# Two-layer gated block with quantized feed-forward: weight preparation merged into the main program

**Trace summary.** How to read it: one execution, slowest core, us unless ns; L and a number is a source line. 1 busy time by engine, 2 the same in 40 slices (tenths; PEclk the granted TensorE clock), 3 DMA queues, 4 the chain that set the end, 5 groups by cost and what they waited for, 6 DMA issues and landing times.

```text
span 889.7 us, 16562 instructions
## 1 busy us (share of the span) xinstructions
PE 731.1 (82%) x5075; PEld 506.9 (57%) x5090; DVE 709.8 (80%) x1228; ACT 487.5 (55%) x936; POOL 446.9 (50%) x328
## 2 busy tenths in 40 slices
PE   0133799999999999878999999999999888878786
PEld 0122778787887877655555666555566432443344
DVE  6864688788888877877989888898887648888985
ACT  1223444444444543324777777777777765555653
POOL 4514565666566654653454554445542015556553
PEclk9965899999999999987999999999999855898999
DMA  7017200000000000000000000000000000001011
GB/s 248 0 54 231 71 1 1 1 1 0 0 0 0 0 1 2 1 0 1 3 2 2 1 1 1 1 1 1 1 1 2 1 1 0 25 24 35 24 36 48
DMA packets 17724, 18.35 MB, mean 21 GB/s; under 512 B 1683, under 2 KB 16916, under 8 KB 17685
## 3 DMA queue, kind: packets, MB, share of 16 engines
q1 hardware_dynamic: 17104, 17.66, 6.2%
q10 hardware_dynamic: 580, 0.20, 0.1%
HBM read 13.39 MB, written 4.19 MB: 20 GB/s over the span
## 4 chain that ended last, share of the span: by engine, by line
PE 46%; DVE 21%; issue 12%; ACT 8%; POOL 4%; DVEq 1%; DMA 1%; POOLq 0%; ACTq 0%; SPq 0%
PE ps_o L626 8%; PE a_ps_t L663 6%; PE a_ps_m L681 6%; DVE maxima L1446 5%; PE a_ps_pv L717 4%; PE a_ps_s L702 3%; DVE f_ps_small L1527 3%; PE ps_gu L597 3%; DVE yscale L1290 2%; PE ps_gu L599 2%; PE ps_gu L598 2%; DVE f_hcode L1543 2%; PE a_ps_pv L725 1%; ACT yn L891 1%; PE f_ps_h L797 1%
## 5 line engine op out<-in xcount | busy, mean ns | idle before, releaser
L1446 DVE TENSOR_REDUCE maxima<-a_ps_m 128x2 f32<-128x512 f32 x256 | 166.3, 686 | 36.8 <-PE a_ps_m L681 36.0
L976 ACT ACTIVATE probs<-a_ps_s 128x512 f32<-128x512 f32 x256 | 149.5, 602 | 44.1 <-PE a_ps_s L702 42.0
L681 PE MATMUL a_ps_m<-stack_t 64*128 64x256 f32 x512 | 107.2, 327 | 17.8 <-DVE maxima L1446 14.6
L681 PEld LDWEIGHTS a_ps_m<-stack_t 64*128 64x128 f32 x512 | 67.9, 187 | 76.1 <-DVE maxima L1446 49.5
L626 PE MATMUL ps_o<-w2t,hqt 128*128 128x256 f32 (+1 forms) x384 | 99.1, 393 | 4.6 <-ACT hqt L912 4.6
L702 PE MATMUL a_ps_s<-stack_t 64*128 64x256 f32 x512 | 100.2, 315 | 3.0 <-DMA stack_t<-neg_max_t 1.9
L1163 POOL TENSOR_TENSOR stack<-roped,stack 128x512 f32<-128x512 f32 x32 | 42.9, 1340 | 116.4 <-DVE stack L1436 114.9
L597 PE MATMUL ps_gu<-w1h,yth 128*128 128x352 f32 x256 | 87.8, 343 | 12.4 <-DVE h L1322 12.4
L717 PE MATMUL a_ps_pv<-probs,v_aug 128*32 128x256 f32 x1024 | 85.3, 406 | 3.0 <-ACT probs L976 2.7
L663 PE MATMUL a_ps_t<-idf,stack 128*128 128x128 f32 x512 | 76.5, 292 | 9.3 <-POOL stack L1163 4.9
L967 ACT CAST stack_t<-a_ps_t 128x512 fp32r<-128x512 f32 x128 | 70.8, 588 | 24.1 <-PE a_ps_t L663 23.2
(11 more groups left out here) (152 smaller groups left out, 1595.3 us busy)
## 6 DMA issues: line engine op xcount, KB each, us to landing
xres<-in_x SPq DMA_DIRECT2D x16, 256.0 KB, 3.2
ctx<-in_ctx SPq DMA_DIRECT2D x16, 256.0 KB, 3.9
out_x<-f_y SPq DMA_DIRECT2D x16, 256.0 KB, 2.1
w_raw<-in_w_gate_up SPq DMA_DIRECT2D x1, 1408.0 KB, 10.6
w_raw<-in_w_fc SPq DMA_DIRECT2D x1, 1024.0 KB, 6.0
w_raw<-in_w_proj SPq DMA_DIRECT2D x1, 1024.0 KB, 12.6
w_raw<-in_w_down SPq DMA_DIRECT2D x1, 704.0 KB, 11.3
stack_t<-neg_max_t SPq DMA_DIRECT2D x32, 8.0 KB
```

The source lines that it names most:

```text
L681: ins = nc.tensor.matmul(a_ps_m[:, half, n, :], a_stack_t[b.par][rows, 0, pair, c * P:(c + 1) * P], a_stack_t[b.par][rows, 1, pair, :], st ...
L976: nc.scalar.activation(a_probs[:, u % 8], a_ps_s[:, u % 2], ACT.Exp).then_inc(a_exp, 1)
L1446: nc.vector.tensor_reduce(a_maxima[:, b.par, c, 4 * quad + half:4 * quad + half + 3:2], a_ps_m[:, half], X, ALU.max).then_inc(a_v_max, 1)
```

**Old kernel.**

| what | us |
|---|---|
| median of 3 runs | 894.05 (893.45 to 894.39) |
| the profiled execution | 891.98 |
| its span in the profile | 889.7 |

**Task.**

```python
x = x + tanh(g_xattn[0]) * decayed_sum(layernorm(x), ctx, ctx)            # r = 0.9*r + k*v; q*r
x = x + tanh(g_ffn[0]) * fp4_ffn(layernorm(x), w_gate, w_up, w_down)      # silu(gate) * up, width 704
x = x + tanh(g_xattn[1]) * attention(layernorm(x), ctx, ctx, heads=16)    # rope, alibi, softmax
x = x + tanh(g_ffn[1]) * bfp_ffn(layernorm(x), w_fc, b_fc, w_proj, b_proj) # gelu, width 1024

def fp4_quant_dequant(w):      # blocks of 16 along the last dim
    scale = maximum(max(abs(wb)) / 6, 1e-12)
    return nearest_fp4(wb / scale) * scale
def block_quant(w, m_bits=3):  # blocks of 32 along the last dim
    scale = exp2(floor(log2(max(abs(wb)))) - m_bits)
    return round(wb / scale) * scale
```

**Modification.**

`build_setup` is gone, and one block of engine programs is left. SyncE loads gate/up first, in two parts (8 and 3 row blocks), between the rows of batches 0 and 1. VectorE, ScalarE and TensorE prepare gate/up between the input work of the first four batches. ScalarE now makes the rounding magnitude (`Abs` with a scale), and three `scalar_tensor_tensor` passes on VectorE replace the former steps after the block scaling. w_down is prepared within the first batch of layer 0, w_fc and w_proj within the last two batches of attention, with GpSimd rounding as before. The bias rows are split over 10 partitions instead of on one, and the ones and bias operands of the bias matmul have 128 rows, all but three zero. Several tiles of attention and of the last stage lie at other places in SBUF.

```diff
-        bias3 = sb("bias3", [3, I1 + D], BF16)
-        ones3 = sb("ones3", [3, P], BF16)
+        bias3 = sb("bias3", [P, I1 + D], BF16)
+        ones3 = sb("ones3", [P, P], BF16)
...
-        build_setup(nc, load, g_xattn, g_ffn, w_gate_up, w_down, w_fc, b_fc, w_proj, b_proj, ident,
-                    decay, gates, idf, idb, w_fc_t, w_proj_t, bias3, ones3, neg_half,
-                    w1h, w1l, w2t, dec)
-        build_main(nc, load, loaded, out_v, rope_cos, rope_sin, alibi, xres, ctx, gates, idf, idb, neg_half,
...
-def build_setup(nc, load, g_xattn, g_ffn, w_gate_up, w_down, w_fc, b_fc, w_proj, b_proj, ident,
...
+V_W = ["amax", "scale", "rinv", "times", "up", "codes", "dequant"]
+W_PARTS = (("w1a", 8 * D), ("w1b", 2 * I0 // P * D - 8 * D), ("w2", C * I0))
+WA, WB, W2 = range(3)
+NQ = (I1 + D) // P
...
+        lasting, right = right, ExitStack()
+        w_raw, w_mag, w_codes, w_amax, w_rinv = {}, {}, {}, {}, {}
+        for part in (W2, WA, WB):
+            name, width = W_PARTS[part]
+            w_raw[part] = high(name + "_raw", [P, width], F32)
+            w_mag[part] = high(name + "_mag", [P, width], BF16)
+            w_codes[part] = high(name + "_codes", [P, width], BF16)
+            w_amax[part] = high(name + "_amax", [P, width // QB0], F32)
+            w_rinv[part] = high(name + "_rinv", [P, width // QB0], F32)
+        right.close()
...
+        w3_raw = low("w3_raw", [P, I1 // P * D], F32)
+        rope_set.close()
         left.close()
 
         F_NB, F_NBH = C * D // QB1, C * I1 // QB1
+        w4_raw = low("w4_raw", [P, C * I1], F32)
+        w3_codes = low("w3_codes", [P, I1 // P * D], BF16)
+        w4_codes = low("w4_codes", [P, C * I1], BF16)
+        left.close()
+        f_hup = low("f_hup", [P, C * I1], F32)
+        f_ht = low("f_ht", [P, 2, C, KH1, P], BF16)
...
+        w1_turns = [(kc, n0) for kc in range(KD) for n0 in (0, 4)] + [(kc, 8) for kc in range(KD)]
...
+            w1_v = w_gate_up.rearrange("(n p) d -> p n d", p=P)
+            sp.dma_start(w_raw[WA][:, :].rearrange("p (n d) -> p n d", d=D), w1_v[:, 0:8, :]).then_inc(w_loaded[WA], 16)
+            load(sp, first)
+            sp.dma_start(w_raw[WB][:, :].rearrange("p (n d) -> p n d", d=D), w1_v[:, 8:, :]).then_inc(w_loaded[WB], 16)
+            load(sp, second)
+            sp.dma_start(w_raw[W2][:, :].rearrange("p (n d) -> p n d", d=I0),
...
+                if not b.shifted(-1):
+                    sp.dma_start(w3_raw[:, :].rearrange("p (n d) -> p n d", d=D),
+                                 w_fc.rearrange("(n p) d -> p n d", p=P)).then_inc(w34_loaded[0], 16)
+                if b.shifted(1) and not b.shifted(2):
+                    sp.dma_start(w4_raw[:, :].rearrange("p (n d) -> p n d", d=I1),
+                                 w_proj.rearrange("(n p) d -> p n d", p=P)).then_inc(w34_loaded[1], 16)
...
+            sp.wait_ge(bias_part, 3)
+            sp.wait_ge(g_laid, 4)
+            for part in range(3):
+                sp.dma_start(bias3[part:part + 1, :].rearrange("o (q n) -> o q n", n=P), bparts[:, part, :]).then_inc(bias_placed, 16)
...
+            def turn_w1(k):
+                kc, n0 = w1_turns[k]
+                part = WA if n0 < 8 else WB
+                pe.wait_ge(v_w[part], len(V_W))
+                if k >= 4:
+                    pe.wait_ge(v_w1low, k - 3)
+                for m, n in enumerate(range(n0, min(n0 + 4, 2 * I0 // P))):
+                    at = (n - (0 if n0 < 8 else 8)) * D + kc * P
+                    ins = nc.tensor.transpose(ps_gu[:, k % 4, m * P:(m + 1) * P], w_raw[part][:, at:at + P], idf[:, :])
+                ins.then_inc(t_w1, 1)
+
+            def turn_w2(k):
+                if k == 0:
+                    pe.wait_ge(v_w[W2], len(V_W))
+                if k == 2:
+                    pe.wait_ge(a_w2, 1)
+                bank = (ps_ta, ps_tb)[k % 2]
+                for m in range(4):
+                    kk, c = 2 * k + m // 2, m % 2
+                    rows = P if kk < KH0 - 1 else LAST0
+                    at = c * I0 + kk * P
+                    ins = nc.tensor.transpose(bank[0:rows, m * P:(m + 1) * P], w_raw[W2][:, at:at + rows], idf[:, :])
+                ins.then_inc(t_w2, 1)
+
+            def turn_w34(k):
+                n, at = k // 2, k % 2
+                pe.wait_ge(g_w34, n + 1)
+                if k >= 2:
+                    pe.wait_ge(a_w34, k - 1)
+                bank = a_ps_m[:, at].rearrange("p a t -> p (a t)").bitcast(BF16)
+                for m in range(8):
+                    if n == 0:
+                        ins = nc.tensor.transpose(bank[:, m * P:(m + 1) * P],
+                                                  w3_codes[:, m * D + at * P:m * D + (at + 1) * P], idb[:, :])
+                    else:
+                        col = (m % 2) * I1 + (4 * at + m // 2) * P
+                        ins = nc.tensor.transpose(bank[:, m * P:(m + 1) * P], w4_codes[:, col:col + P], idb[:, :])
+                ins.then_inc(t_w34, 1)
+
...
                 pe.wait_ge(a_yt, b.count(1, 1))
                 pe.wait_ge(v_low, b.count(1, 1))
+                if not b.shifted(-1):
+                    pe.wait_ge(v_w1low, len(w1_turns))
...
                     l0_turn_input(b.shifted(1))
+                    for k in range(KH0 // 2):
+                        turn_w2(k)
...
+                if not nxt:
+                    pe.wait_ge(a_mt, B)
+                    turn_w34(0)
+                    turn_w34(1)
...
+                    if not nxt and m == 8:
+                        turn_w34(2)
+                        turn_w34(3)
...
-                    pe.wait_ge(a_mt, B)
+                    pe.wait_ge(a_w34, 4)
+                    pe.wait_ge(bias_placed, 48)
                     ff_fc(lead[0], 0)
...
+            pe.wait_ge(const_loaded, 32)
             l0_decayed_sum(first)
             l0_decayed_sum(second)
+            for k in range(len(w1_turns)):
+                turn_w1(k)
             l0_turn_input(first)
...
+            def w_magnitude(part):
+                act.wait_ge(v_w[part], upto_w("times"))
+                nc.scalar.activation(w_mag[part][:, :], w_raw[part][:, :], ACT.Abs, scale=FP4_LIFT).then_inc(a_wmag[part], 1)
+
+            def w1_high(k):
+                kc, cols = w1_span(k)
+                act.wait_ge(t_w1, k + 1)
+                nc.scalar.copy(w1h[:, kc, cols], ps_gu[:, k % 4, 0:cols.stop - cols.start]).then_inc(a_w1, 1)
+
+            def w2_out(k):
+                act.wait_ge(t_w2, k + 1)
+                bank = (ps_ta, ps_tb)[k % 2]
+                for m in range(2):
+                    rows = P if 2 * k + m < KH0 - 1 else LAST0
+                    ins = nc.scalar.copy(w2t[0:rows, 2 * k + m, :], bank[0:rows, m * D:(m + 1) * D])
+                ins.then_inc(a_w2, 1)
+
+            def w34_out(k):
+                n, at = k // 2, k % 2
+                act.wait_ge(t_w34, k + 1)
+                to = w_fc_t[:, at, :] if n == 0 else w_proj_t[:, 4 * at:4 * at + 4, :].rearrange("p k n -> p (k n)")
+                nc.scalar.copy(to, a_ps_m[:, at].rearrange("p a t -> p (a t)").bitcast(BF16)).then_inc(a_w34, 1)
+
...
             l0_square(first)
+            l0_x_norm(first)
+            w_magnitude(WA)
             l0_square(second)
-            l0_x_norm(first)
+            bias_high(0)
             l0_x_norm(second)
+            bias_high(1)
+            w_magnitude(WB)
+            bias_high(2)
             l0_square(third)
             l0_y_norm(first)
             l0_x_norm(third)
+            for k in range(len(w1_turns)):
+                if k == 4:
+                    l0_y_magic(first)
+                w1_high(k)
             l0_square(fourth)
-            l0_y_magic(first)
             l0_input_out(first)
             over_batches(act, l0_body, L0_AHEAD, L0_BEHIND)
...
+                else:
+                    act.wait_ge(bias_loaded, 32)
+                nc.scalar.copy(bparts[:, part, :], (braw, brest, braw)[part][:, :]).then_inc(bias_part, 1)
+
             def l0_square(b):
                 act.wait_ge(loaded[b.par], b.j * 32 + 32)
                 if b.shifted(-2):
@@ -941,6 +880,8 @@
                 if prv:
                     l0_hidden_out(prv, 0)
                     l0_hidden_out(prv, 1)
+                else:
+                    w_magnitude(W2)
...
+                elif b.shifted(1):
+                    w34_round(0)
+                    w34_round(1)
...
+            def w34_round(n):
+                raw, codes = ((w3_raw, w3_codes), (w4_raw, w4_codes))[n]
+                magic_b = f_spread(bfp[:, n, :], C * I1 // QB1)
+                pool.wait_ge(v_w34, 3 * n + 3)
+                nc.gpsimd.tensor_tensor(f_blocks(raw[:, :]), f_blocks(raw[:, :]), magic_b, ALU.add).then_inc(g_w34_up, 1)
+                pool.wait_ge(g_w34_up, n + 1)
+                nc.gpsimd.tensor_tensor(f_blocks(codes[:, :]), f_blocks(raw[:, :]), magic_b, ALU.subtract).then_inc(g_w34, 1)
...
+                if not prv:
```

(129 more changed lines are left out.)

215 lines of the change are left out of this document (32 added, 183 removed).

**Forecast.** The prediction took the kernel before, up to the first gate/up matmul, as bound by order, not by an engine. 894.05 - 44.6 + 5 + 6 gave about 860.5 us, stated as 861, range 851 to 873.

**Outcome.** Change in run time: -3.5%.

| kernel | median us | lowest to highest | runs |
|---|---|---|---|
| before | 894.22 | 893.45 to 898.89 | 4 |
| changed | 864.17 | 860.40 to 865.11 | 4 |

The ratio is 0.9646, with a 95% interval of 0.9601 to 0.969: 30 us less. The profiled execution of the changed kernel took 860.40 us, the lowest of its four, so differences between the two profiles come out 1.5 us larger than those of the medians.

The account below looks back on a forecast made before the run.

Parts of the forecast that it names:

- First gate/up at 44 us, minus 44.6 us: Start of layer 0: the first gate/up matmul would start at 44 us instead of 88.6, saving 44.6 us.
- 17, 4 and 10.86 us: VectorE before the first gate/up matmul: 2816-wide weight chain about 17 us, six low parts about 4, input work 10.86.
- 4 us had been added: Before the first gate/up matmul: 4 us allowed for hand-overs between GpSimd, ScalarE and VectorE.
- 0.9 earlier than assumed: VectorE's first real operation, on landed weights, was taken to start at 8.19 us, as before.
- both kinds of work running together: Before the first gate/up matmul: weight preparation (61.00 us) and input work (27.60 us) would run together, not in sequence.
- w_down in the first batch, part is absorbed: plus 5 us: First layer-0 batch: about 9 us of VectorE and 3 us of transposes, partly absorbed by idle time, cost 5 us.
- about 7 us of VectorE's idle time: First layer-0 batch: VectorE's 7 us idle from 88.6 to 106 us would absorb part of w_down's chain.
- w_fc and w_proj in the last attention batches: plus 6 us: Last two attention batches, TensorE 94% busy: reduces, GpSimd passes, transposes, copies and the first w_fc matmul's wait cost 6 us.
- the main term: Front of the kernel: minus 44.6 us from the first gate/up matmul starting at 44 us instead of 88.6.
- The way to the other side: Attention and last feed-forward: new tile places cause 1.6 us waits in some 30 batches, about 899 us; slower: chance 0.04.

**Why the prediction was right, and which of its terms were off.**

**The main cause: what no longer stands ahead of the input chain.** The kernel took 864.17 us instead of 894.22 because the first gate/up matmul of layer 0 starts at 46.0 us instead of 88.0. Before, VectorE's input work began at 65.0 us, behind all weight work, the change of block and the load of the rope and alibi tables. VectorE's timeline of the kernel before, a cut: first and last step of gate/up's chain to the codes, first and last pass of w_down, the first step that waits for a table, the first input step.

```profile
11.89 3.09 DVE L266 TENSOR_REDUCE w_amax<-w_raw 128x176 f32<-128x2816 f32 x1 [0.96 <-DMA w_raw<-in_w_gate_up]
...
31.92 3.09 DVE L275 TENSOR_TENSOR w_codes<-w_raw,w_magic 128x2816 bf16<-128x2816 f32 x1
...
46.28 1.62 DVE L266 TENSOR_REDUCE w_amax<-w_raw 128x88 f32<-128x1408 f32 x1
...
55.46 1.63 DVE L294 TENSOR_TENSOR w_raw<-w_codes,w_amax 128x1408 f32<-128x1408 bf16 x1
...
64.69 0.18 DVE L1570 CAST bias_hi<-bias 128x32 fp32r<-128x32 f32 x1 [7.60 <-DMA bias<-in_alibi]
...
65.03 0.75 DVE L1261 BATCH_NORM_STATS2 stats<-xres 128x6 f32<-128x256 f32 x2
```

A kernel whose only difference from the changed one is that all gate/up weight passes come before any input work took 866.95 us; its input work began at 25.2 us and its first gate/up matmul at 48.8. Between those two starts, 65.0 and 25.2 us, lie 39.8 us, and the timelines divide them:

- Gate/up's first pass starts 4.7 us earlier, since gate/up is loaded first and not behind w_fc. With the w_fc and w_proj steps left out of the kernel before and the loads kept, that pass still started at 12.04 us.
- Gate/up's chain to the codes took 23.1 us, and the new one, dequantization included, takes 18.1. Of the old one, 4.2 us were VectorE steps stretched beside GpSimd passes: without the w_fc and w_proj steps it took 18.9.
- GpSimd's dequantization, the transposes and the low parts took another 11.3 us (the low parts now fit into the input chain).
- w_down's passes took 10.8 us, its transposes and copies and the change of block 4.0, the tables another 4.0.

The input chain itself takes as long as before (23.6 us with the low parts, against 23.0). Interleaving input work with weight work is worth the last 2.8 us. Apart from this and from the w_fc and w_proj steps, the division is read from timelines and was not tried term by term.

**"First gate/up at 44 us, minus 44.6 us".** Right in size: 46.0 us, minus 42.0. The VectorE work was sized right: 17, 4 and 10.86 us had been added up to 31.9, and VectorE was busy 31.4 us. Its idle time after the first pass was 7.4 us where 4 us had been added, and the first pass started at 7.3 us, 0.9 earlier than assumed. Another 0.6 us of the difference is the old start, which had been read as 88.60 from the chain of waits. The picture behind the term was partly wrong too: it spoke of both kinds of work running together, and the kernel with all weight passes first reached its first gate/up matmul at 48.8 us, so 39 of the 42 us come without any of this.

**"w_down in the first batch, part is absorbed: plus 5 us".** This is the step that failed, in size and in the waits behind it. From the first gate/up matmul to the first hidden rounding the kernel took 28.4 us instead of 17.6: plus 10.8. The prediction set about 7 us of VectorE's idle time in that stretch against w_down's passes. They took 11.2 us, and VectorE's idle time stayed at 7.5 us (17.6 minus 10.1 before, 28.4 minus 20.8 after), so nothing was absorbed. The longest gap (5.7 us) stands before VectorE's first hidden multiply, and the passes stand behind it in VectorE's order. The last gap (3.4 us) was made by w_down itself, by way of ScalarE. Timeline of the changed kernel, a cut:

```profile
62.44 3.84 POOL L1110 TENSOR_TENSOR hs<-h,hrinv 128x1408 f32<-128x1408 f32 x1 [1.45 <-DVE hrinv L1281]
...
67.79 1.62 DVE L1421 SCALAR_TENSOR_TENSOR w_raw<-w_codes,w_amax 128x1408 f32<-128x1408 bf16 x1
...
70.62 0.65 ACT L796 COPY w2t<-ps_ta 128x256 f32<-128x256 f32 x2 [7.83 <-PE ps_ta L435]
...
72.47 0.63 ACT L796 COPY w2t<-ps_ta 128x256 f32<-128x256 f32 x2 [0.35 <-PE ps_ta L435]
...
73.00 1.38 ACT L866 ACTIVATE hmag<-hs 128x1408 bf16<-128x1408 f32 x1
```

The same magnitude step in the kernel before:

```profile
104.18 1.38 ACT L927 ACTIVATE hmag<-hs 128x1408 bf16<-128x1408 f32 x1 [2.28 <-POOL hs L1131]
```

The hidden rounding needs this magnitude of the hidden tile that GpSimd scales. Before, ScalarE made it as soon as GpSimd was done. In the changed kernel GpSimd was done at 66.3 us, but the magnitude stands behind w_down's copies in ScalarE's order, these wait for transposes and for w_down's last VectorE pass, and it began at 73.0. So the 10.8 us are 2.9 us more up to GpSimd's pass, 1.2 us more in this pass (3.84 instead of 2.59), and 6.7 us between it and the magnitude.

With 4.1 us of w_down's passes moved ahead of the first hidden multiply, 2.1 us came back; ScalarE's order stayed, and the rounding again came 5.0 us after w_down's last pass. No run changed ScalarE's order alone. VectorE was free at 71.0 us and rounded at 74.4, so that change could bring 3.4 us at most in this stretch, an estimate from these rows. With all of w_down's work in front of the first gate/up matmul, the batch took 17.0 us, the front 5.5 us more (VectorE busy 8.7 us more and idle 3.0 us less, from a start 0.3 us earlier), and the kernel 856.44 us, against 864.17 for the change: the change was right to merge, and lost 5 to 8 us (5.9 by the trace) with the place it gave to w_down.

One of the passes also took 3.88 us instead of 1.62, while GpSimd scaled the hidden tile from 62.44 to 66.28 us. In the kernel before, a VectorE step on 176 elements took 3.46 us beside a GpSimd pass that ended at 18.37 us, just ahead of its own end at 18.47. The Trainium skill, page "GPSIMD Engine Reference", section "Specifications", has GpSimd's SBUF interfaces shared with VectorE, in contention with VectorE instructions in a 2-port perf mode or with two SBUF inputs. The trace agrees on the 3.88 us step, which has two; the 3.46 us step has one, and the trace doesn't show in which mode it ran.

**"w_fc and w_proj in the last attention batches: plus 6 us".** Too much. Batch 14 of attention lengthened by 4.8 us. With these steps left out, that batch was back at 18.7 us and the kernel took 861.70 us, 2.5 less, with overlapping ranges. The next batch made up for most of it, at a higher clock. The same steps left out of the kernel before brought 2.5 us too (892.74 to 890.23), although VectorE's work there fell by 12.2 us: VectorE then waited for gate/up's load and for GpSimd instead. So these steps had been mostly hidden in the old first block. In the new front VectorE is idle for 7.4 us in all, and what they would cost there wasn't tried.

**Not in the prediction: TensorE's clock near the end.** The last 24.4 us of attention before had a granted clock of 0.52; the changed kernel has 0.92 and takes 20.5 us. This goes with the w_fc and w_proj steps: in five profiles with them the clock there was 0.92, 0.92, 0.92, 0.69 and 0.69, in three without them 0.52, 0.52 and 0.57. Batches 14 and 15 together took 43.6 us in the changed kernel, 42.8 before, and 42.6 with the steps left out, so the clock hid most of their cost there. In the two profiles at 0.69 the two batches took 46.2 and 46.4 us. How the steps raise the clock stays open. In the next 29 us the clock is 0.80 instead of 0.56. With the bias operands back at 3 rows it fell to 0.57 there and the kernel took 868.84 us, while the last 20 us of attention kept their 0.92. So the 128-row bias operands hold the clock up in these 29 us. It is not so in the rest of the last part, where the kernel before had 0.95 and the changed one 0.91. Their worth stays open between 1 and 9.5 us (first to last output took 126.6 to 133.5 us in three profiles with 3 rows, 124.0 to 125.5 in five with 128).

**The sum.** Forecast: minus 44.6, plus 5, plus 6 from 894.05 gives 860.5. In the profiles: minus 42.0 at the first gate/up matmul, plus 12.6 by the first attention result (10.8 of it in the first batch), minus 2.0 from there to the end. The direction was right, and so was the main term, a front that is no longer bound by order. The other two were not: the cost of w_down was sized at half and its wait for ScalarE was missing, and the last steps were given a cost of 6 us where clock and bias operands turned it into a small gain. These misses are plus 7.6 and minus 8.0 us and cancel, so that 861 came within 3 us of 864.17 is in part luck. The way to the other side, new tile places that make each batch wait, didn't come: attention from batch 0 to batch 13 took 251.7 us, and 251.8 before, and the last part from its first output on took 124.0 us, and 126.6 before.

**What to carry to other kernels.**

When a preparation phase is merged into the main program, list what stands ahead of the first critical matmul on each engine, with load order and the change of block. Most of the gain is in what leaves that list; interleaving the rest adds little when one engine does both. Before a deferred piece is put into a later batch, look where that engine's idle time lies in its own order: idle time ahead of the piece is not available to it, and a chain start with much waiting may be the cheaper place. Then look at the piece's steps on the other engines: here the batch's own magnitude step stood behind the piece's copies on ScalarE and waited 6.7 us for them. A piece left out of a kernel tells what it costs where it stands, which its busy time does not; it doesn't tell what it would cost at its old place once the waits that hid it there are gone.

**What the runs showed of the hardware.**

The granted clock at the start of the last part depended on a matmul that adds a bias: with 3 rows of contraction its first 29 us had 0.56, 0.57 and 0.50, with 128 rows, all but three of them zero, 0.80, 0.85, 0.80, 0.79 and 0.82. The matmul itself is no shorter with 3 rows. Two rows of the kernel before, groups by line and shape from its first to its last output, show 400 ns for 3 rows and 397 ns for 128, each for 512 columns: busy us, mean ns, idle before.

```profile
L784 PE MATMUL f_ps_fc<-w_fc_t,f_xt 128*128 128x512 bf16 x85 | 27.8, 397 | 2.2 <-issue 2.2
L782 PE MATMUL f_ps_fc<-bias,ones 3*128 3x512 bf16 x49 | 19.6, 400 | 3.3 <-ACT f_xt L1025 3.3
```

Some VectorE steps that started while a GpSimd pass ran ended about their usual time after its end: a step on 176 elements took 3.46 us and ended 0.1 us after the pass; one on 1408 elements that otherwise took 1.62 us took 3.88 and ended 1.5 us after it. A reduce over 1408 elements was not held: it took 1.62 us beside a GpSimd pass (at 46.28 us in the kernel before, pass from 44.14 to 47.78), and 1.62 us with GpSimd idle. GpSimd was held too: its scaling of the first hidden tile took 3.84 us when a VectorE pass with two inputs had started 0.2 us ahead of it, and 2.59 us without.
